# Small loads moved to ScalarE's queue, bias rows placed before later weights, and eps folded into the statistics of a three-layer kernel

**Trace summary.** The page is one execution under the profiler, slowest core; times in us unless marked ns, Lnnn a source line. Parts: engine busy times, 40 slices in busy tenths (PEclk is TensorE's granted clock), DMA queues, the critical chain, the costliest instruction groups (busy, mean ns, idle before and its releaser), DMA issues.

```text
span 201.1 us, 4419 instructions; the slowest of 8 cores (194.9 to 201.1 us)
## 1 busy us (share of the span) xinstructions
PE 156.3 (78%) x1526; PEld 117.2 (58%) x1526; DVE 130.3 (65%) x340; ACT 110.7 (55%) x285; POOL 102.6 (51%) x166
## 2 busy tenths in 40 slices
PE   0084286999898506798999999999999898886762
PEld 0071042595477504587878878778877794554531
DVE  6267054794988304457787898698688748766551
ACT  4143028776777530465781468588579725773320
POOL 8036124925810004458579863666476265373572
PEclk9999999996999965769999999999999999998799
DMA  1899930004256999650000005300000000000022
GB/s 46 266 293 342 296 105 2 0 7 104 59 120 162 194 215 163 138 113 0 5 3 0 2 3 143 69 0 0 5 0 3 2 0 26 3 18 13 2 80 78
DMA packets 19736, 15.48 MB, mean 77 GB/s; under 512 B 13751, under 2 KB 17393, under 8 KB 19202
## 3 DMA queue, kind: packets, MB, share of 16 engines
q1 hardware_dynamic: 19374, 15.14, 30.0%
q10 hardware_dynamic: 340, 0.06, 0.2%
HBM read 10.96 MB, written 1.08 MB: 60 GB/s over the span
## 4 chain that ended last, share of the span: by engine, by line
PE 49%; SPq 19%; DVE 8%; DMA 7%; issue 6%; POOL 6%; ACT 3%; POOLq 0%; DVEq 0%; ACTq 0%
PE banks L1288 8%; PE banks L1302 8%; DMA bias_rows<-s_bias_parts 6%; SPq L777 6%; SPq L305 5%; SPq L773 5%; PE banks L1637 4%; PE banks L960 4%; PE banks L1716 3%; PE banks L975 3%; PE banks L1651 2%; POOL w_qvk L461 2%; PE banks L1693 2%; PE banks L1675 2%; PE banks L1661 2%
## 5 line engine op out<-in xcount | busy, mean ns | idle before, releaser
L1288 PE MATMUL banks<-f_x_split,w_fc 128*128 128x256 bf16 x192 | 22.6, 273 | 0.0
L1302 PE MATMUL banks<-w_fc,f_h_split 128*128 128x256 bf16 x192 | 22.1, 273 | 0.0
L1302 PEld LDWEIGHTS banks<-w_fc,f_h_split 128*128 128x128 bf16 x192 | 18.8, 98 | 2.1
L1288 PEld LDWEIGHTS banks<-f_x_split,w_fc 128*128 128x128 bf16 x192 | 18.5, 98 | 2.7
L809 POOL TENSOR_TENSOR x_all<-x_all,a_branch 128x256 f32<-128x256 f32 x8 | 6.3, 792 | 23.6 <-DVE a_branch L1067 23.6
L960 PE MATMUL banks<-w_qk,a_x_split 128*128 128x512 bf16 x48 | 15.1, 464 | 2.8 <-POOL a_x_split L804 2.8
L1249 ACT ACTIVATE f_h<-banks,columns 128x256 f32<-128x256 f32 x32 | 13.3, 473 | 5.7 <-PE banks L1288 4.8
L1207 POOL TENSOR_TENSOR f_h_split<-f_h,f_h_split 128x256 bf16<-128x256 f32 x16 | 12.4, 784 | 7.6 <-DVE f_h_split L1349 7.6
L1029 DVE TENSOR_REDUCE a_sums<-a_squares 128x32 f32<-128x512 f32 x8 | 8.6, 1074 | 7.5 <-ACT a_squares L836 7.5
L790 POOL TENSOR_TENSOR a_rstd<-a_var_eps,minus_half 128x1 f32<-128x1 f32 x8 | 4.4, 551 | 15.0 <-DVE a_var_eps L1015 15.0
L873 ACT ACTIVATE a_e<-banks,minus_shift 128x1024 f32<-128x1024 f32 x8 | 8.9, 1114 | 5.2 <-PE banks L941 5.2
(11 more groups left out here) (179 smaller groups left out, 444.6 us busy)
## 6 DMA issues: line engine op xcount, KB each, us to landing
s_fc_full<-in_w_fc SPq DMA_DIRECT2D x2, 1024.0 KB, 11.7
a_k_stack<-a_qk_t SPq DMA_DIRECT2D x24, 64.0 KB, 2.2
a_q_stack<-a_qk_t SPq DMA_DIRECT2D x12, 128.0 KB, 2.3
s_ada<-in_w_ada SPq DMA_DIRECT2D x2, 512.0 KB, 10.8
x_all<-in_x SPq DMA_DIRECT2D x4, 256.0 KB, 9.3
a_gain<-gammas SPq DMA_DIRECT2D x2, 512.0 KB, 13.1
f_gain<-gammas SPq DMA_DIRECT2D x2, 512.0 KB, 16.3
a_gain<-in_cond SPq DMA_DIRECT2D x2, 512.0 KB, 5.9
```

The lines of the kernel that those rows point to most:

```text
L1288: last = pe.matmul(ps_h[pair % 2][:, i], m.w_fc1[:, ws, c, f * P:(f + 1) * P], x2_split[a][:, xs, c], start=(k == 0 and c == 0), stop=(k = ...
L1302: last = pe.matmul(ps_y[:, i], h_split[a][:, hs, f, i * P:(i + 1) * P], m.w_fc2[:, ws, f], start=False, stop=(f == F_CHUNKS - 1 and k == 2))
```

**Timings so far.**

| what | value |
|---|---|
| time, median of 3 runs | 202.12 us (201.6 to 203.92) |
| profiled execution, its own time | 202.84 us |
| its span, slowest core | 201.1 us (cores 194.9 to 201.1) |
| busy share of the span: PE, DVE, ACT, POOL | 78%, 65%, 55%, 51% |
| PE busy tenths in slices of 5 us, from 60 us on | 8 5 0 6 7 9 |
| share of the chain of waits: PE, SyncE's queue, DVE, DMA | 49%, 19%, 8%, 7% |
| the queue that carries SyncE's DMAs | 19374 packets, 15.14 MB |
| the queue that carries ScalarE's DMAs | 340 packets, 0.06 MB |

**Computes.**

```python
ada = silu(cond) @ ada_w.T + ada_b
gamma1, gamma2, scale1, scale2, shift1, shift2 = ada.reshape(B, 1, 6, C)...
x1 = _ln(x) * (scale1 + 1.0) + shift1            # eps 1e-6
q, k, v = heads(x1 @ mat_qkv_w.T + qkv_bias)     # 16 heads of 16
probs = softmax(l2norm(q) * sm @ l2norm(k).T)
x = x + (probs @ v @ proj_w.T + proj_b) * gamma1
x2 = _ln(x) * (scale2 + 1.0) + shift2
x = x + (gelu(x2 @ fc1_w.T + fc1_b) @ fc2_w.T + fc2_b) * gamma2
xn = layer_norm(x) * norm_g + norm_b             # eps 1e-5
q = softmax(xn @ Wq + bq, -1); k = softmax(xn @ Wk + bk, 1); v = xn @ Wv + bv
y = q @ (k.T @ v)                                # per head
h = layer_norm(y, sn_g, sn_b) * (1.0 + scale) + shift
x = x + gate * (silu(h) @ out_W + out_b)
```

**Change tried.** There are four parts, and all the order lists are set anew with them (nearly every place number in the four layers; only those of SyncE, of ScalarE's attention stages and of VectorE's reductions are shown).

1. Loads: on ScalarE's queue the biases come first. SyncE places the bias rows right after the first five loads, ahead of x's later parts and the later weights. The store of the gammas and the load of `a_gain` go from SyncE's to ScalarE's queue; the load of `f_gain` goes ahead of the second pair's stacking.
2. The squares of q and k are written in the order of the heads, so that their reduction reads sixteen neighbours.
3. The statistics have nine columns, of which the last three are an empty group (count 0, mean 0, squares C*eps) for the aggregation; the eight-fold adding of eps to the variance on VectorE is gone in every layer.
4. The first modulation is made in two banks with a signal each for scale and shift, and the first product of queries and keys takes the high part of the weights first, without the low part being there.

```diff
     def sync(sp):
         def load_first(t):
             load(cond_sb[:], cond, cond_here)
             load(ada1[:], w_ada1, ada1_here)
             load_x(0)
             load(qk_full[:], w_qk, qk_here)
             load(v_full[:], w_v, v_here)
+
+        def load_rest(t):
             load_x(1)
...
         return [
-            (load_first, (0,)),
-            (place_rows, (1,)),
-            (load_linear, (2,)),
-            (store_gammas, (5,)),
-            (load_fc2, (8,)),
+            (load_first, (1,)),
+            (load_rest, (3,)),
+            (place_rows, (2,)),
+            (load_linear, (4,)),
+            (load_fc2, (10,)),
         ]
...
+            load(bias_full[:], biases, biases_here)
             load(m.columns[:], columns, m.columns_here)
             load(heads_in[:], head_scale.to_broadcast([P, H]), heads_here)
-            load(bias_full[:], biases, biases_here)
...
+            pool.memset(m.stats[:, :, 6:8], 0.0).then_inc(m.consts_made, 1)
+            pool.memset(m.stats[:, 0:8, 8:9], C * 1e-6).then_inc(m.consts_made, 1)
+            pool.memset(m.stats[:, 8:12, 8:9], C * 1e-5).then_inc(m.consts_made, 1)
...
         return [
-            (load_gain, (10,)),
-            (stack_qk, (3, 4, 6, 7, 9, 12, 13, 14)),
+            (stack_qk, (0, 5, 7, 8, 9, 11, 12, 13)),
         ]
...
-            pool.wait_ge(var_eps_made, t.n + 1)
+            pool.wait_ge(mean_made, t.n + 1)
             reuse(pool, x_hat_made, t, 4)
-            pool.tensor_tensor(rstd[a][:], var_eps[a][:], m.minus_half[:, 0:1], ALU.pow).then_inc(rstd_made, 1)
+            pool.tensor_tensor(rstd[a][:], mean_var[a][:, 1:2], m.minus_half[:, 0:1], ALU.pow).then_inc(rstd_made, 1)
...
+        def load_gain(t):
+            act.wait_ge(m.gammas_stored, 16 * SEQ)
+            for s in range(SEQ):
+                act.dma_start(gain[s * L:(s + 1) * L], m.gammas[s:s + 1, 0].to_broadcast([L, TILES, C])).then_inc(gain_here, 16)
...
-            act.activation(squares[a][:], ps_qk[a], ACT.Square).then_inc(squared, 1)
+            act.activation(by_head(squares[a][:]), in_turn(ps_qk[a]), ACT.Square).then_inc(squared, 1)
...
-            (square, (8, 9, 24, 25, 38, 39, 50, 53)),
+            (load_gain, (48,)),
+            (square, (10, 12, 24, 25, 39, 40, 53, 54)),
...
-            after(pe, m.w_qk_made, t.n == 0)
-            for i, (xs, ws) in enumerate(SPLITS):
+            after(pe, m.w_qk_high_made, t.n == 0)
+            for i, (xs, ws) in enumerate(X_FIRST):
+                after(pe, m.w_qk_made, t.n == 0 and ws == LO)
...
-            dve.bn_aggr(mean_var[a][:], stats[a][:]).then_inc(mean_made, 1)
-            dve.wait_ge(mean_made, t.n + 1)
-            dve.tensor_scalar(var_eps[a][:], mean_var[a][:, 1:2], 1e-6, None, ALU.add).then_inc(var_eps_made, 1)
+            dve.bn_aggr(mean_var[a][:], stats[a]).then_inc(mean_made, 1)
...
-            dve.tensor_reduce(by_part(sums[a][:]), of_heads(squares[a][:]), X_AXIS, ALU.add).then_inc(summed, 1)
+            dve.tensor_reduce(sums[a][:], squares[a][:].rearrange("p (h e) -> p h e", e=HD), X_AXIS, ALU.add).then_inc(summed, 1)
...
-            (reduce_norms, (18, 23, 37, 38, 46, 47, 57, 58)),
+            (reduce_norms, (25, 26, 37, 38, 47, 48, 58, 59)),
...
         return [
-            (load_gain, (11,)),
+            (load_gain, (6,)),
         ]
...
+def by_head(a):
+    return a.rearrange("p (x g e) -> p x e g", e=HD, g=G_)
```

More of the change, by code:

```diff
@@ L290, in setup_layer @@
     products = sem("products")
-    COND_TURNED, SCALE1, GAMMAS, SCALE2, EMBEDDING, NORM3_QV, NORM3_K = range(1, 8)
+    COND_TURNED, SCALE1, SHIFT1, GAMMAS, SCALE2, EMBEDDING, NORM3_QV, NORM3_K = range(1, 9)
     biases_split = sem("biases_split")
@@ L336, in place_rows @@
                              ).then_inc(m.rows_here, 16)
[L338 to L342, removed]
         def load_fc2(t):
@@ L367, in begin, with store_gammas @@
             act.preload_act_table_set("natural_log_exp_and_others")
+        def store_gammas(t):
+            act.wait_ge(gammas_made, 1)
+            for s in range(SEQ):
+                act.dma_start(m.gammas[s].rearrange("l n c -> n l c"),
+                             gamma_rows[slice(s, B, SEQ)].rearrange("n (l c) -> n l c", l=2)).then_inc(m.gammas_stored, 16)
         def heads(t):
@@ L397, in scalar @@
             (heads, (1,)),
+            (store_gammas, (35,)),
             (qk_high, (4,)),
             (v_high, (6,)),
[L400 to L403, removed]
+            (high(m.w_proj, proj_full[:], proj_here), (8,)),
+            (high(m.w_fc1, fc1_full, fc1_here), (23,)),
+            (high(m.w_fc2, fc2_full, fc2_here), (75,)),
+            (qvk3_high, (81,)),
         ]
@@ L466, in gpsimd @@
             (cleared, (1,)),
[L467 to L476, removed]
+            (head_mask, (32,)),
+            (proj_low, (24,)),
+            (fc_low(m.w_fc1, 2, 0), (25,)),
+            (fc_low(m.w_fc1, 2, 1), (26,)),
+            (fc_low(m.w_fc1, 2, 2), (27,)),
+            (fc_low(m.w_fc1, 2, 3), (28,)),
+            (fc_low(m.w_fc2, 3, 0), (39,)),
+            (fc_low(m.w_fc2, 3, 1), (40,)),
+            (fc_low(m.w_fc2, 3, 2), (41,)),
+            (fc_low(m.w_fc2, 3, 3), (42,)),
             (qvk3_low(0), (51,)),
@@ L487, in turn_cond, with modulation1, modulation2 @@
             last.then_inc(products, 1)
[L489 to L495, removed]
+        def modulation1(t):
+            pe.wait_ge(cond_t_made, 1)
+            pe.wait_ge(ada1_here, 16)
+            for k, to in enumerate((ps_mod, ps_shift)):
+                for n in range(NC_):
                     for c in range(NC_):
-                        cols = slice((at + to) * B, (at + to + 1) * B)
-                        last = pe.matmul(ps_mod[:, cols], weight[:, c, to * P:(to + 1) * P], cond_t[:, c, :],
+                        last = pe.matmul(to[:, n * B:(n + 1) * B], ada1[:, c, (k * NC_ + n) * P:(k * NC_ + n + 1) * P], cond_t[:, c, :],
                                          start=(c == 0), stop=(c == NC_ - 1))
                 last.then_inc(products, 1)
-            return stage
+        def modulation2(t):
+            pe.wait_ge(ada2_here, 16)
+            pe.wait_ge(m.modulation1_made, 1)
+            for k in range(2 * NC_):
+                for c in range(NC_):
+                    last = pe.matmul(ps_mod[:, k * B:(k + 1) * B], ada2[:, c, k * P:(k + 1) * P], cond_t[:, c, :],
+                                     start=(c == 0), stop=(c == NC_ - 1))
+            last.then_inc(products, 1)
         def gammas(t):
             pe.wait_ge(ada_gamma_here, 16 * 2)
+            pe.wait_ge(m.modulation1_made, 2)
             for c in range(NC_):
@@ L532, in tensor @@
             (turn_cond, (0,)),
-            (modulation(0, ada1, ada1_here), (1,)),
-            (gammas, (10,)),
-            (modulation(2 * NC_, ada2, ada2_here), (19,)),
+            (modulation1, (1,)),
+            (gammas, (9,)),
+            (modulation2, (17,)),
             (embedding, (20,)),
@@ L655, in vector @@
             (split_biases, (1,)),
[L656 to L662, removed]
+            (scales1, (9,)),
+            (shifts1, (10,)),
+            (qk_low, (15,)),
+            (v_low, (19,)),
+            (gammas, (34,)),
+            (modulations2, (39,)),
+            (modulations3, (45,)),
+            (carry_biases3, (52,)),
             (fold_norm3, (53,)),
@@ L682, in sem @@
         return ctx.enter_context(nc.semaphore(f"a_{name}"))
-    stats = sb("stats", [P, 6], F32, 4)
+    stats = [m.stats[:, i] for i in range(4)]
     mean_var = sb("mean_var", [P, 2], F32, 4)
-    var_eps = sb("var_eps", [P, 1], F32, 4)
     rstd = sb("rstd", [P, 1], F32, 4)
@@ L756, in sync @@
     def sync(sp):
[L757 to L760, removed]
         def stack_qk(t):
@@ L796, in shift @@
             pool.wait_ge(x1_scaled, t.n + 1)
+            after(pool, m.modulation1_made, 2 * (t.n == 0))
             pool.tensor_tensor(by_seq_of_tile(x1_t[a][:]), by_seq_of_tile(x1_t[a][:]), by_tile(m.shift1, t), ALU.add
@@ L811, in gpsimd @@
         return [
[L812 to L815, removed]
+            (rstd_of, (2, 3, 8, 9, 10, 11, 18, 20)),
+            (shift, (4, 5, 12, 13, 16, 17, 23, 30)),
+            (x1_low, (6, 7, 14, 15, 21, 22, 29, 31)),
+            (add, (33, 34, 37, 38, 48, 49, 61, 62)),
         ]
@@ L989, in tensor @@
         return [
[L990 to L997, removed]
+            (turn_x, (2, 3, 6, 8, 11, 14, 19, 26)),
+            (queries_keys, (4, 5, 13, 15, 22, 23, 31, 35)),
+            (values, (7, 10, 18, 24, 29, 47, 50, 70)),
+            (turn_qk, (12, 16, 21, 25, 32, 38, 43, 46)),
+            (scores, (30, 33, 39, 45, 51, 54, 60, 71)),
+            (probs_v, (34, 37, 44, 49, 55, 57, 65, 74)),
+            (turn_o, (36, 41, 48, 53, 59, 64, 69, 79)),
+            (project, (40, 42, 56, 58, 63, 68, 76, 85)),
         ]
@@ L1002, in statistics @@
             a = t.slot(4)
```

(59 more changed lines are left out.)

189 lines of the change are left out of this document (86 added, 103 removed).

**Estimate beforehand.** The prediction saw TensorE standing still in two stretches for DMAs of SyncE's queue. Terms 4.5 + 3.5 + 0.5 + 0.5 = 9 us, less 2, took 202.1 to 195 us, range 189.5 to 200.5.

**After the run.** The kernel now needs 6.6% less time.

| | before | after |
|---|---|---|
| time, median | 203.02 us (201.6 to 204.03, 4 runs) | 189.38 us (187.78 to 190.03, 4 runs) |
| ratio after to before, 95% interval | | 0.9336 (0.9232 to 0.9441) |
| profiled execution, its own time | 202.84 us | 187.78 us |
| its span, slowest core | 201.1 us | 186.1 us |
| its spans, median of the eight cores | 199.1 us | 185.5 us |

The change brings 13.6 us; 7 were forecast, and the time lies 0.1 us under the lower end of the range. A slice is now 4.65 us long.

The account below looks back on a forecast made before the run.

Parts of the forecast that it names:

- The new order would cost 2 us: Long stage between 95 and 165 us, TensorE full: 2 us taken off the 9 us sum, not passed on because of the order.
- The fear about the full stage: Between 95 and 165 us, where TensorE is full, the new order would keep 2 us of the gain from being passed on.
- The bias rows, 5.5 us less 1 us given back: At the start, the first query-key product's 5.5 us wait for bias rows falls away; 1 us given back leaves 4.5 us.
- The feared payback by x's later parts: At the start, x's later parts start only after the bias rows' placing, which gives back 1 us.
- The gammas off SyncE's queue, 3.5 us: From 65 to 85 us, with `a_gain` on ScalarE's queue, a third of TensorE's some 11 us idle returns: 3.5 us.
- The reduction, 600 ns in place of 1074: VectorE's reduction of squares over neighbours takes some 600 ns, not 1074; 3.8 us in eight, of which perhaps 0.5 counts.
- Squares and eps together: Two terms: 0.5 us from the shorter reduction on VectorE, 0.5 us in the last stage from statistics without adding eps.
- The way to the other side: `f_gain`, ahead of the second pair's stacking, delays SyncE and the stacks: about 206 us; slower by over 1% had 0.07.
- the 206 us: Time forecast if `f_gain`'s load ahead of the second pair's stacking loses the start's gains again with some more.

**Why the prediction was right in direction and half the size.**

The main cause of the 13.6 us is that the attention stage gets going 11 us earlier: the first copy of queries and keys into the stacks for the scores is issued at 32.7 us in place of 43.8 us on the median core. Two things make it so, and each was shown by a run. With bias rows and biases late again, all else as changed, the kernel took 197.9 us (8.5 us lost); with the old order on the four compute engines, all else as changed, 196.1 us (6.7 us lost). These are not shares that add up: with the gammas put back on SyncE's queue 3.2 us are lost and with squares and eps undone 2.6 us, and the four losses sum to 21 us of a change of 13.6. Built up from the kernel before, the start's loads alone bring 4.7 us (203.0 to 198.3), all the other parts under the old order 2.3 us more (to 196.1), and the new order 6.7 us (to 189.4); the 2.3 us don't show on the median core, whose profiled span is 191.4 and then 191.3 us. The first modulation in two banks was not run by itself; under the old order the wait before the first product of queries and keys stayed at 2.75 us, under the new one it is 1.84 us.

- **The new order would cost 2 us. Wrong, and this is the step that failed.** The prediction took 2 us off for what the long, full stage could not pass on "because of the new order", and did not look for what the order does at the start. It brings 6.7 us. In the old order ScalarE's normalisation of the third tile stood behind squares and values of the first tiles, which themselves waited for TensorE; with the old order it came at 25.0 us, with the new one at 18.9 us. With the new order only up to the first stacking the kernel took 192.3 us, and beside the kernel before on its own chip its ratio was 0.9314, against 0.9336 for the whole change. The fear about the full stage was in part right: from the last stacking to the end the changed kernel takes 112.3 us on the median core, and with the old order 109.2, so that of 8.9 us won at the last stacking 5.8 are left at the end. But that isn't shown to be the new order's doing: in the new order, too, that stretch takes 110.6 us with the gammas put back and 110.8 us with the start's loads put back, where it begins later. The step failed because it counted a loss and no gain against it. Beside the kernel before (113.7 us) the stretch takes nothing off the whole change.
- **The bias rows, 5.5 us less 1 us given back: right mechanism, size near by the times, too small within the change.** The 5.5 us are the wait of the weight load on the slowest core; the matmul stood 4.6 us there and 1.5 to 4.6 us on the eight cores, for rows that were issued behind eight later loads, and in the kernel after it doesn't wait. Alone the early loads brought 4.7 us by the times (3.4 by the ratio, 6 to 8 by the median core); in the new order their lack costs 8.5 us (the wait is 6.6 us there on the slowest core). The feared payback by x's later parts isn't seen: the third tile's x_hat comes 5.9 us earlier with the loads alone. The median core's first stacking moves by 6.7 us where the rows' matmul moves by 4.5; a small part of what is over is that the six matmuls behind the wait took 2.77 us before and 2.10 us with the loads alone (slowest cores); the rest was not traced.
- **The gammas off SyncE's queue, 3.5 us: size near, but the wait was another.** The prediction took the idle time from 65 to 85 us for a wait for the stackings, two of whose issues took over 5 us. With gammas, `a_gain` and `f_gain` put back on SyncE's queue the kernel took 192.6 us, 3.2 us more, and two stacking issues of 4.97 and 5.31 us stand again behind the large loads. But what TensorE stood for is `a_gain`: VectorE waited 9.65 us for it to land, and TensorE 10.56 us behind VectorE (7.1 to 10.6 us on the eight cores, with at most 0.6 us for stacks). The kernel before had this wait too, 8.28 us on its slowest core (2.7 to 8.3 us on the eight), and only then 1.48 us for the stacks. That the size came out near the forecast is luck in this respect, and the run doesn't part `a_gain`'s queue from its place behind fc2 and from `f_gain`'s place. In the changed kernel `a_gain` has landed at 52.5 us on the median core, 11 us earlier than with the gammas put back, and is no longer waited for; in its place TensorE waits 3.1 to 4.7 us for the second pair's stacks. The Trainium skill (DMA: Bandwidth & Descriptors, section "Issuing engines are not separate DMA queues") says that DMAs of all issuing engines share the same 16 DMA engines and that issuing from several of them saves only the sequencer's time for the issue, usually small. The first half agrees with this trace: between 50 and 60 us all DMA engines are busy in the kernel after too (a share of 1.05), and SyncE's issues grow to 2.32 us while `a_gain` is on its way from ScalarE's queue. The second half agrees with a reservation: an issue isn't small once large loads are under way, 5 us against the usual 0.62 us.
- **The reduction, 600 ns in place of 1074: nearly right, 684 ns.** That ScalarE's strided squares cost "a little" was too low: 1041 ns against 597 ns, 3.6 us more in eight. Squares and eps together (1 us forecast) are probably worth more: without them the kernel took 191.9 us, 2.6 us more, and 2.8 us more on the median core, though the ratio to the kernel before on the same chip (0.9308, 0.9199 to 0.9417) would allow nothing as well.
- **The way to the other side**, `f_gain` holding the second pair's stacking up, came in a small form. SyncE's two issues of it took 1.24 us together, and the second pair's first issue came at 41.6 us; but with both gains now loaded around the second pair, that pair's nine issues took 10.4 us on the median core against 6.5 us before, and the slice of 1 tenth that is left is TensorE's wait for them (3.88 us on the slowest core). The third pair's fell from 15.5 to 7.2 us in exchange, so that the balance was a gain and the 206 us did not come.
- **Chances.** Faster by over 1% had 0.84 and came true. The range ended 0.1 us above the time; a gain from the order had no term in the sum.

**What to carry to other kernels.**

In a merged fixed order, look first at the head of each engine's list: independent work of later tiles (here statistics and x_hat of tile three) belongs ahead of work that waits for the first tiles' products, and a misplacement there delays everything behind it, here by 5.4 us at the first stacking. Small transfers that gate the first product belong ahead of the bulk loads that are needed later. A large load that is off the chain of waits can still be what an engine stands for: beside the chain, read what ends the idle time of the engine in question, and of the engine that it waits for. When a diff sets all orders anew, cost that as a part of its own by following the first tiles through each list, and compare marks over all cores, not just the slowest one's trace.

**What the runs showed of the hardware that was not expected.**

The granted clock doesn't show every slow matmul. The windows of the kernel before (stretch, its length, busy us and count of PE, PEld, DVE, ACT and POOL, granted clock, DMA share, GB/s) read 1.00, the upper level of 2.4 GHz, behind the wait for the rows, where TensorE had stood still for 4.6 us:

```profile
26.00:29.00 3.00, 3.00 (x9) 1.23 (x10) 1.93 (x6) 0.60 (x1) 0.34 (x1) 1.00 0.49 148
...
36.00:39.00 3.00, 3.00 (x18) 1.75 (x19) 2.58 (x8) 2.12 (x6) 2.90 (x5) 1.00 0.00 0
```

In the first stretch six matmuls of 512 columns take 2.77 us, in the second 1.46 us. A stretch of the kernel after shows the same 2.77 us at a granted clock of 0.54, near the lower level of 1.2 GHz, and TensorE was busy for all of 30 to 40 us there:

```profile
34.00:38.00 4.00, 4.00 (x13) 1.72 (x12) 3.96 (x7) 2.16 (x5) 4.00 (x4) 0.54 0.62 131
```

So the duration of a known matmul is the surer reading of the two. Why the record reads 1.00 in the first case no run here shows.

An issue on one queue grows while a large load of another queue is under way. In the kernel after, `a_gain` (1 MB) was issued on ScalarE's queue at 41.7 and 42.2 us and had landed by 51.0 us on the slowest core. `f_gain` had landed by 45.4 us, and fc2 was issued at 51.7 us only. Between 45.3 and 51.6 us SyncE's stacking issues, 0.62 us where no large load was under way, took up to 2.32 us. So in this kernel the load that moved to the other queue still held up the small ones of the first.

A strided pattern moved a cost rather than removing it. The squares' reduction over elements 16 bytes apart took 1074 ns and over neighbours 684 ns on VectorE, 3.1 us less in eight, while ScalarE's squares, now written to elements 64 bytes apart, went from 597 to 1041 ns, 3.6 us more in eight. The Trainium skill (SBUF — State Buffer, the note on cachelines) says that each access that crosses into a new 16-byte line pays a penalty, and the direction of both numbers agrees with it.
